# Edge sums of the second graph: eight blocks a group, one-hot rows on ScalarE, weights in PSUM, unrolled programs

## The edit

Groups have eight blocks (J = 8), in 32 groups. `pick` and `oh_lo` are made on ScalarE, each as Abs(x - y) and then Relu(1 - that). The exponentials are written to PSUM (`weighed`), and so are the weighed messages. `msg` has four buffers, and the gathers read the indices from `idx` directly. All programs are written out in place of loops. VectorE's turn is cut in two, `weights(g)` and `spreads(g)`, and `weights(g+1)` stands ahead of `spreads(g)`. The declarations are left out of the diff here, and so are the lines taken out, which are those of the kernel before as printed above; in them `ps_s` becomes two times two banks and `oh_hi` gets three buffers.

```diff
...
+                for g in range(LG):
+                    if g >= 2:
+                        sp.wait_ge(far_done, g - 1)
+                    sp.dma_start(lo_rows[:, g % 2, :], k.ffn_lo_r[g * J * Q:(g + 1) * J * Q].partition_broadcast(P)).then_inc(row_in[g % 2], 16)
 
             @block.gpsimd
             def _(pool):
                 nc.gpsimd.iota(r125[:], [[1, P]], base=0, channel_multiplier=0, allow_small_or_imprecise_dtypes=True).then_inc(made, 1)
                 nc.gpsimd.iota(r25[:], [[1, NT]], base=0, channel_multiplier=0, allow_small_or_imprecise_dtypes=True).then_inc(made, 1)
+                nc.gpsimd.iota(minus_p[:], [[0, 1]], base=0, channel_multiplier=-1, allow_small_or_imprecise_dtypes=True).then_inc(made, 1)
                 nc.gpsimd.memset(zero[:], 0.0).then_inc(made, 1)
...
+                pool.wait_ge(loaded, 48)
+                for g in range(LG):
+                    if g >= R:
+                        pool.wait_ge(scaled, g - R + 1)
+                    for j in range(J):
+                        n = g * J + j
+                        nc.gpsimd.indirect_dma_start(msg[:, g % R, j, :], None, table, bass.IndirectOffsetOnAxis(idx[:, n:n + 1], 0)).then_inc(msg_in[g % R], 16)
 
             @block.tensor
             def _(pe):
...
+                def targets(g):
+                    pe.wait_ge(pick_done, g + 1)
+                    if g >= 2:
+                        pe.wait_ge(picked_done, 2 * (g - 1))
+                    for j in range(J):
+                        at = j % 4 * HT
+                        ins = nc.tensor.matmul(ps_s[:, g % 2, j // 4, at:at + HT], pick[:, g % 2, j * Q:(j + 1) * Q], tgt[:].rearrange("p h t -> p (h t)"), start=True, stop=True)
+                    ins.then_inc(sc_mm, 1)
+                def sums(g):
+                    pe.wait_ge(lo_done, g + 1)
+                    for j in range(J):
+                        pe.wait_ge(ready, g * J + j + 1)
+                        nc.tensor.matmul(ps[:, 0:NT * W], oh_lo[:, g % 2, j, :], spread[:, g % 2, j, :], start=False, stop=False).then_inc(mm, 1)
+                pe.wait_ge(made, 4)
                 nc.tensor.matmul(ps[:, 0:NT * W], zero[:, 0:P], zero[:], start=True, stop=False)
                 nc.tensor.matmul(ps_q[:, 0:H], k.ones[0:1, 0:Q], top[0:1, :], start=True, stop=True).then_inc(topped, 1)
...
+                targets(0)
+                for g in range(LG):
+                    if g + 1 < LG:
+                        targets(g + 1)
+                    sums(g)
                 nc.tensor.matmul(ps[:, 0:NT * W], zero[:, 0:P], zero[:], start=False, stop=True).then_inc(mm, 1)
 
             @block.scalar
             def _(act):
...
+                def picks(g):
+                    act.wait_ge(row_in[g % 2], 16 * (g // 2 + 1))
+                    if g:
+                        act.wait_ge(pick_done, g)
+                    nc.scalar.activation(far[:], lo_rows[:, g % 2, :], ACT.Abs, bias=minus_p[0:P, :]).then_inc(far_done, 1)
+                    act.wait_ge(far_done, g + 1)
+                    if g >= 2:
+                        act.wait_ge(sc_mm, g - 1)
+                    nc.scalar.activation(pick[:, g % 2, :], far[:], ACT.Relu, scale=-1.0, bias=1.0).then_inc(pick_done, 1)
+                def places(g):
+                    if g:
+                        act.wait_ge(lo_done, g)
+                    for j in range(J):
+                        n = g * J + j
+                        ins = nc.scalar.activation(off[:, j, :], r125[:], ACT.Abs, bias=minus_lo[:, n:n + 1])
+                    ins.then_inc(off_done, 1)
+                    act.wait_ge(off_done, g + 1)
+                    if g >= 2:
+                        act.wait_ge(mm, (g - 1) * J)
+                    nc.scalar.activation(oh_lo[:, g % 2, :, :], off[:], ACT.Relu, scale=-1.0, bias=1.0).then_inc(lo_done, 1)
+                def exps(g):
+                    act.wait_ge(e_done, g + 1)
+                    if g >= 2:
+                        act.wait_ge(ready, (g - 1) * J)
+                    nc.scalar.activation(rows_of(g)[:, :, F:W], e[:, g % 2, :, :], ACT.Exp).then_inc(exp_done, 1)
+                act.wait_ge(made, 4)
+                picks(0)
+                act.wait_ge(known, 1)
+                places(0)
+                for g in range(LG):
+                    if g + 1 < LG:
+                        picks(g + 1)
+                    exps(g)
+                    if g + 1 < LG:
+                        places(g + 1)
                 act.wait_ge(own_e, 1)
                 nc.scalar.activation(own[:, :, F:W], v1[:], ACT.Exp).then_inc(own_a, 1)
 
             @block.vector
             def _(dve):
                 c = Chain(dve, chain)
...
+                def weights(g):
+                    b = g % 2
+                    if g >= 3:
+                        dve.wait_ge(ready, (g - 2) * J)
+                    nc.vector.tensor_tensor(oh_hi[:, g % 3, :, :], tile_of[:, g * J:(g + 1) * J].unsqueeze(2).to_broadcast([Q, J, NT]),
+                                            r25[:].unsqueeze(1).to_broadcast([Q, J, NT]), ALU.is_equal).then_inc(hi_done, 1)
+                    dve.wait_ge(sc_mm, g + 1)
+                    dve.wait_ge(hi_done, g + 1)
+                    for q in range(2):
+                        nc.vector.tensor_tensor(picked[:, 4 * q:4 * q + 4, :, :], ps_s[:, b, q, 0:4 * HT].rearrange("p (j h t) -> p j h t", j=4, t=NT),
+                                                oh_hi[:, g % 3, 4 * q:4 * q + 4, :].unsqueeze(2).to_broadcast([Q, 4, H, NT]), ALU.mult).then_inc(picked_done, 1)
+                    dve.wait_ge(picked_done, 2 * g + 2)
+                    c.link(nc.vector.tensor_reduce(s_dst[:].rearrange("p j h -> p (j h)"), picked[:].rearrange("p j h t -> p (j h) t"), AX_X, ALU.add))
+                    c.step(nc.vector.tensor_tensor(e1[:, :, 1, :], topq[:].unsqueeze(1).to_broadcast([Q, J, H]), s_dst[:], ALU.add))
+                    dve.wait_ge(msg_in[g % R], 16 * J * (g // R + 1))
+                    c.link(nc.vector.tensor_tensor(e1[:, :, 0, :], msg[:, g % R, :, F:W], s_dst[:], ALU.add))
+                    c.link(nc.vector.scalar_tensor_tensor(e2[:], e1[:], 0.2, e1[:], ALU.mult, ALU.max))
+                    if g >= 2:
+                        dve.wait_ge(exp_done, g - 1)
+                    nc.vector.tensor_tensor(e[:, b, :, :], e2[:, :, 0, :], e2[:, :, 1, :], ALU.subtract).then_inc(e_done, 1)
+                def spreads(g):
+                    b = g % 2
+                    dve.wait_ge(exp_done, g + 1)
+                    nc.vector.tensor_tensor(rows_of(g)[:, :, 0:F].rearrange("p j (h d) -> p j h d", h=H), msg[:, g % R, :, 0:F].rearrange("p j (h d) -> p j h d", h=H),
+                                            rows_of(g)[:, :, F:W].unsqueeze(3).to_broadcast([Q, J, H, F // H]), ALU.mult).then_inc(scaled, 1)
+                    dve.wait_ge(scaled, g + 1)
+                    for j in range(J):
+                        if g >= 2:
+                            dve.wait_ge(mm, (g - 2) * J + j + 1)
+                        nc.vector.tensor_tensor(spread[:, b, j, :].rearrange("p (t f) -> p t f", t=NT), oh_hi[:, g % 3, j, :].unsqueeze(2).to_broadcast([Q, NT, W]),
+                                                rows_of(g)[:, j, :].unsqueeze(1).to_broadcast([Q, NT, W]), ALU.mult).then_inc(ready, 1)
                 dve.wait_ge(loaded, 48)
...
+                c.link(nc.vector.tensor_copy(dstf[:], dsti[:]))
+                split_index(nc, c, dstf[:], tile_of[:], lo[:], dsti[:])
+                nc.vector.tensor_scalar(minus_lo[:], lo[:], -1.0, None, ALU.mult).then_inc(known, 1)
                 dve.wait_ge(topped, 1)
                 c.link(nc.vector.tensor_copy(topq[:], ps_q[:, 0:H]))
...
+                dve.wait_ge(made, 4)
+                for g in range(LG + 1):
+                    if g < LG:
+                        weights(g)
+                    if g:
+                        spreads(g - 1)
 
                 mine = tgt[:].rearrange("p h t -> p t h")
                 c.link(nc.vector.tensor_tensor(v1[:], own[:, :, F:W], mine, ALU.add))
@@ -2245,7 +2247,7 @@
                 for h in range(H):
                     c.step(nc.vector.tensor_tensor(own[:, :, 4 * h:4 * h + 4], own[:, :, 4 * h:4 * h + 4], own[:, :, F + h:F + h + 1].to_broadcast([P, NT, 4]), ALU.mult))
                 c.wait()
...
+                dve.wait_ge(mm, GT + 1)
```

More of the change, by code:

```diff
@@ L2072, in small_edge_sums @@
     W = F + H
-    Q, GT = 128, 256
+    Q, GT, J, R = 128, 256, 8, 4
+    HT = H * NT
+    LG = GT // J
     with stage(k) as s:
[L2075 to L2089, removed]
+        idx, dsti = s.sb("idx", [Q, GT], I32), s.sb("dsti", [Q, GT], I32)
+        dstf, tile_of, lo, minus_lo = (s.sb(n, [Q, GT]) for n in ("dstf", "tile_of", "lo", "minus_lo"))
+        r125, r25, minus_p = s.sb("r125", [Q, P]), s.sb("r25", [Q, NT]), s.sb("minus_p", [Q, 1])
+        msg = s.sb("msg", [Q, R, J, W])
```

(64 more changed lines are left out.)

## The computation

```python
h = (x_flat @ W_gat).reshape(M, HEADS, NUM_EXPERTS)
src = jnp.concatenate([edge_index[0], loops])
dst = jnp.concatenate([edge_index[1], loops])
a_src = (h * att_src).sum(-1)
a_dst = (h * att_dst).sum(-1)
e = jax.nn.leaky_relu(a_src[src] + a_dst[dst], negative_slope=0.2)
e_max = jax.ops.segment_max(e, dst, num_segments=M)
ee = jnp.exp(e - e_max[dst])
denom = jax.ops.segment_sum(ee, dst, num_segments=M)
alpha = ee / (denom[dst] + 1e-16)
msg = h[src] * alpha[:, :, None]
agg = jax.ops.segment_sum(msg, dst, num_segments=M)
```

## The kernel as it stood

| | |
|---|---|
| time, median of 3 runs | 6764.31 us (6760.52 to 6771.76) |
| profiled execution, its own time | 6771.63 us |
| its span | 6769.9 us |
| mean granted clock of TensorE | 0.803 |
| busy in the span | PE 65%, PEld 46%, DVE 53%, ACT 35%, POOL 46% |
| the stage of these edge sums | from 3779.96 us to about 4215 us of the span |

### One profiled run, no edit

How to read it: one execution, slowest core, us unless ns; L and a number is a source line. 1 busy time by engine, 2 the same in 40 slices (tenths; PEclk the granted TensorE clock), 3 DMA queues, 4 the chain that set the end, 5 groups by cost and what they waited for, 6 DMA issues and landing times. The chain is left out here.

```text
span 6769.9 us, 67441 instructions
## 1 busy us (share of the span) xinstructions
PE 4399.5 (65%) x16548; PEld 3082.8 (46%) x16548; DVE 3583.8 (53%) x8044; ACT 2382.4 (35%) x5140; POOL 3130.3 (46%) x3069
## 2 busy tenths in 40 slices
PE   6899666569438870245545676895888593666573
PEld 3566444457326650112234443674666482333362
DVE  3444456531367766469834688224777415555512
ACT  4688533312123321155422111222333122777221
POOL 3577677524527760125410365000777123777145
PEclk9899877779767775679978799997777696777797
DMA  6333533336436661124330121001666362766154
GB/s 182 98 115 114 103 105 105 92 116 199 127 85 161 161 145 42 42 67 132 115 75 9 36 46 36 21 7 45 163 165 157 85 193 81 213 208 188 31 171 136
DMA packets 548863, 739.95 MB, mean 109 GB/s; under 512 B 191408, under 2 KB 405950, under 8 KB 545309
## 3 DMA queue, kind: packets, MB, share of 16 engines
q1 hardware_dynamic: 384062, 387.18, 20.7%
q0 software_dynamic: 164528, 349.77, 19.0%
HBM read 596.01 MB, written 143.55 MB: 109 GB/s over the span
## 5 line engine op out<-in xcount | busy, mean ns | idle before, releaser
L589 PE MATMUL ps<-msg,same 128*125 128x256 f32 (+2 forms) x3328 | 1283.8, 540 | 604.4 <-DMA msg<-rel_rows,src_rel 233.1
L589 PEld LDWEIGHTS ps<-msg,same 128*125 128x125 f32 x3328 | 772.0, 256 | 964.7 <-DVE msg L702 266.9
L565 POOL DMA_INDIRECT msg<-d_gat,src_i x832 | 791.0, 951 | 265.9 <-issue 181.9
L478 POOL DMA_INDIRECT rec<-rec,slot_i x391 | 423.2, 1082 | 191.9 <-issue 118.7
L565 POOL DMA_INDIRECT msg<-d_lin,src_i x416 | 393.4, 946 | 209.4 <-issue 96.2
L565 POOL DMA_INDIRECT msg<-rel_rows,src_rel x416 | 396.7, 954 | 142.9 <-issue 83.2
L1235 ACT ACTIVATE hid<-ps_h,b 128x250 f32<-128x250 f32 x348 | 163.6, 470 | 725.8 <-PE ps_h L1200 725.8
L635 ACT ACTIVATE off<-ramp_r,minus_lo 128x125 f32<-128x125 f32 x1248 | 390.6, 384 | 10.6 <-PEq L58 10.6
L641 ACT ACTIVATE same<-off 128x500 f32<-128x500 f32 x208 | 128.9, 620 | 679.5 <-PE ps L589 679.3
L420 PE MATMUL ps_f<-w,hs 128*128 128x256 f32 x1568 | 366.1, 387 | 3.0 <-DVE hs L458 3.0
L576 PEld LDWEIGHTS ps_v<-vt,pick 125*128 125x128 f32 x1664 | 273.6, 238 | 193.8 <-issue 175.2
(11 more groups left out here) (558 smaller groups left out, 9191.1 us busy)
## 6 DMA issues: line engine op xcount, KB each, us to landing
lo_rows<-lo_r SPq DMA_DIRECT2D x208, 256.0 KB, 3.5
fil<-rec SPq DMA_DIRECT2D x104, 512.0 KB, 4.3
rows<-bc_d SPq DMA_DIRECT2D x96, 447.0 KB, 3.5
w<-in_L_ffn_w SPq DMA_DIRECT2D x80, 512.0 KB
w<-in_L_ffn_w SPq DMA_DIRECT2D x32, 1024.0 KB
rel_rows<-row SPq DMA_DIRECT2D x25, 896.0 KB
answered<-y POOLq DMA_DIRECT2D x86, 224.0 KB
lo_rows<-ffn_lo_r SPq DMA_DIRECT2D x64, 250.0 KB
```

The costliest lines, as they stand in the source:

```text
L478: nc.gpsimd.indirect_dma_start(k.rec, bass.IndirectOffsetOnAxis(slot_i[0:rows, c:c + 1], 0), rec[0:rows, g % R, j, :], None).then_inc(sent ...
L565: nc.gpsimd.indirect_dma_start(msg[:, g % R, j, :], None, table, bass.IndirectOffsetOnAxis(idx[:, n:n + 1], 0)).then_inc(msg_in[g % R], 16)
L589: nc.tensor.matmul(ps[:, j, 0:width], same[:, g % 2, j, :], msg[:, g % R, j, 0:width], start=True, stop=True).then_inc(mm, 1)
```

## Forecast, written ahead of the run

It took VectorE and TensorE alternating as the bound: 7.1, 2.1 and about 4.2 us made 13.5 a round, 14.1 with clock dips. Thirty rounds (423 us) plus start and end gave 35 us more, 6796 us, range 6771 to 6824.

## Measured

The kernel now needs 1.1% more time.

The changed kernel took 6838.18 us (median of 4 runs, 6837.94 to 6843.01), the kernel before beside it 6767.6 us. The ratio is 1.0107, 95% interval 1.009 to 1.0125: slower by about 70 us. The profiled execution of the changed kernel has a span of 6835.8 us, 65.9 us above that of before.

A forecast was written before the change was run, and what follows sets the result against it.

The forecast's parts named there:

- That the two engines would alternate: In the edge-sum stage, VectorE and TensorE take turns because of their program orders, which sets the pace; slower given 0.84.
- A round of 13.5 us at full clock: Eight blocks of edge sums, TensorE's matmuls and then VectorE's steps one after the other, take 13.5 us.
- The forecast's terms, 7.1, 2.1 and 4.2 us: Parts of one round: sixteen matmuls of sums 7.1, sixteen of targets 2.1, VectorE from `picked` to first `spread` about 4.2.
- 0.6 us a round for dips of the clock: TensorE's part of each round lengthens at the average granted clock of 0.91, from 13.5 to about 14.1 us.
- Start and end of the stage: Before the rounds two groups are gathered, about 3812 us; behind them two groups of sums take 14 us.
- The sum: Thirty rounds take 423 us, the sums end near 4249 against 4213, 35 us more, so the kernel takes 6796 us.
- The rival, a stage set by GpSimd's gathers with the kernel at 6680 us: If engines overlap, GpSimd's 10.0 us a group shrinks the edge-sum stage by about 80 us; chance of faster 0.08.
- The forecast's 1.25 us for a gather: GpSimd's time for each gather in the edge-sum stage, 8 x 1.25 = 10.0 us for eight blocks.
- VectorE's load for eight blocks: VectorE needs some 9.2 us: 5.4 `spread`, 1.14 `picked`, 1.0 reduction, 1.2 small steps, and gaps.

## Afterwards

### Why the prediction was right in direction and too small in size

**Main cause.** VectorE's program has `weights(g+1)` ahead of `spreads(g)`, and TensorE's has `targets(g+1)` behind `sums(g-1)`. So VectorE waits for all of TensorE's burst (the sixteen matmuls that sum one group), and TensorE waits for VectorE's row of small steps: a ring of waits. In every round (one group of eight blocks) TensorE is idle for 3.99 us, and 3 to 6 us of the burst behind it run at the lower of its two clock levels. The two together made the measured 14.8 us a round against 12.9 for the same eight blocks in the kernel before, 58 us in thirty rounds. With only the order of VectorE's two halves changed, the kernel took 6690.6 us instead of 6838.2. With the order left and TensorE's idle time filled with matmuls of zeros, it took 6762.9 us, 9 us below the kernel before beside it (6772.2). So the ring at full clock ate 72 of the 82 us that the change could have brought (6762.9 against 6690.6), and the low clock cost another 75.

**That the two engines would alternate: right.** The forecast read it off the two programs. VectorE's idle time ahead of `picked` was 208 us, until TensorE's target scores. With TensorE's target scores made two groups ahead and VectorE's order kept, it was 8 us and the kernel took 6692.3 us.

**A round of 13.5 us at full clock: too long.** With TensorE's clock held at 1.00 by the zeros a round took 12.70 us. The forecast's terms, 7.1, 2.1 and 4.2 us, add up to 13.4. TensorE starts its targets 6.8 us after its sums and needs 1.93 for them, 8.7 us where the forecast had 9.2; from there to the start of the sums 3.99 us passed where it had 4.2. The overlap of one burst with the next, and of consecutive VectorE instructions, had been counted as time. By this alone the change would have come out level with the kernel before.

**0.6 us a round for dips of the clock: the step that failed.** The forecast took the average granted clock of the kernel before, 0.91, and spread it over TensorE's part of the round. (By 0.91, 9.2 us would take 0.9 us longer, and the 7.1 us of sums alone 0.7; it wrote 0.6.) But in the kernel before TensorE stood still for no more than some 1.8 us ahead of most bursts of eight matmuls, and 47 of its 64 bursts ran in 3.62 us or less, at full clock. A slow burst and a fast one of the kernel before:

```profile
4002.40 5.31 PE L2147 MATMUL ps<-spread,oh_lo 128*125 128x500 f32 x8 [1.86 <-DVE spread L2226]
...
4014.99 3.62 PE L2147 MATMUL ps<-spread,oh_lo 128*125 128x500 f32 x8 [1.80 <-DVE spread L2226]
```

In the changed kernel the idle time is 3.99 us in every round, and no round escapes the low level. Two of three bursts start at it. The third, the one of 8.64 us, starts at a granted clock of 1.00, which falls to 0.50 within its first 0.6 us. Three bursts that follow each other, and the last one of 32 matmuls, on the timeline:

```profile
4020.54 9.93 PE L2134 MATMUL ps<-spread,oh_lo 128*125 128x500 f32 x16 [3.99 <-DVE spread L2224]
...
4036.22 8.64 PE L2134 MATMUL ps<-spread,oh_lo 128*125 128x500 f32 x16 [3.99 <-DVE spread L2224]
...
4050.61 8.55 PE L2134 MATMUL ps<-spread,oh_lo 128*125 128x500 f32 x16 [3.99 <-DVE spread L2224]
...
4258.09 15.35 PE L2134 MATMUL ps<-spread,oh_lo 128*125 128x500 f32 x32 [3.99 <-DVE spread L2224]
```

A burst took 9.93, 8.64 or 8.55 us, over and over, against 6.94 with the idle time filled. The mean round was 14.81 us, so the term was 2.1 us and not 0.6. The Trainium skill, in "TensorE: Matmul & The Clock Gate", section "HAM oscillation — how this bites in real kernels", describes a kernel whose short bursts of matmuls are parted by waits for a DMA, so that each burst starts at the low clock, and says that the transition cost is "paid 32 times instead of once". This trace agrees in the main, with waits for VectorE in place of a DMA: 31 of its 32 bursts have idle time ahead of them and run partly at the low level, 21 from their start and 10 from within 0.6 us of it, and the last followed the one before it without a gap.

**Start and end of the stage: right within 2 us each.** The rows are the first load, VectorE's second wait for a gather, and the first burst of sums:

```profile
3779.39 0.36 SPq L2097 DMA_DIRECT2D idx<-in_ffn_src_c  x1
...
3812.07 0.25 DVE L2209 TENSOR_TENSOR e<-msg,s_dst 128x32 f32<-128x32 f32 x1 [5.07 <-DMA msg<-d_small,idx]
...
3813.86 9.16 PE L2134 MATMUL ps<-spread,oh_lo 128*125 128x500 f32 x16 [9.21 <-DVE spread L2224]
```

The forecast had the rounds begin when two groups are gathered, at about 3812. The sixteenth gather ended VectorE's wait at 3812.07, and the first sums started at 3813.9. The kernel before needed four gathers, and had its first sums at 3802.7. The last two bursts took 15.35 us instead of the 14 forecast.

**The sum.** The sums ended at 4273.4 us and not at 4249. Of the 24 us missing, 21 are rounds (thirty times 0.7: the clock term 1.5 too small, the full-clock round 0.8 too long), the rest start and end. The two errors in the round have opposite signs and cancel in part. The forecast also slipped in adding up: 4249 against 4213 is 36 us more, where it wrote 35, and its 6796 us is only 32 above the 6764.3 us from which it started. The stage accounts for 60.7 of the 65.9 us between the two profiled spans. The remaining 5 us lie in stages whose code is the same; the medians' difference is 70.6. Their cause stays open: in the five traces of this study the stage begins between 3768.4 and 3784.9 us behind the same code, so some microseconds are spread.

**The rival, a stage set by GpSimd's gathers with the kernel at 6680 us,** did not come, but its price was nearly right. Once the ring was broken, in either way, the rounds took 9.9 to 10.0 us and the kernel 6691 or 6692 us. The forecast's 1.25 us for a gather is not what its own row gives (1.02 + 0.3), but it is what the gathers took: 0.945 us and 0.30 between two. VectorE's load for eight blocks, forecast at 9.2 us, was 8.0.

### What to carry to other kernels

When a two-stage pipeline is built across two engines, write down for each engine the order of its steps, and follow one item around: a step that runs one item ahead on one engine, and whose input is made one item ahead on the other, has no slack left, however little either engine is busy. Price the ring (here 8.7 + 4.0 us) beside the engines' loads (8.0 of VectorE, 8.7 of TensorE, 10.0 of GpSimd) and take the largest. And when a change makes TensorE's idle time longer and regular, take the clock from a stretch that has such gaps, not from the average of a stage that hasn't.

### What the runs showed of the hardware that was not expected

More matmuls made the kernel faster. 3.54 us of multiplied zeros in each round took TensorE's granted clock from 0.85 to 1.00 over the thirty rounds and the kernel from 6838.2 to 6762.9 us.

The lengths of the slow bursts repeated with a period of three rounds (9.93, 8.64, 8.55 us) over the whole stage, while the idle time ahead of each was 3.99 us in all of them. The idle time just ahead of a burst doesn't decide alone. With VectorE's order changed, 6 of the 32 bursts were still slow, 8.46 to 9.90 us, behind gaps of 1.56 to 3.60 us, while others behind gaps of up to 2.62 us took 6.94; the granted clock was 0.96 over thirty rounds. With the target scores made two groups ahead, the gaps were 0.39 to 1.44 us from the fourth to the thirtieth burst, and each of these took 6.94 us. In the kernel before, 5.31 us followed a gap of 1.86 us and 3.62 us one of 1.80. What sets slow and fast bursts apart behind such gaps stays open.
